# An attention block and an RWKV block on one chip: idle products in fp32, a folded weight read twice as wide, two small products side by side, and a new order around the gates and the second normalisation

## The chip, the cores and the metric

The kernel runs on the 8 cores of one Trainium2 chip. The batch of 32 samples is split, 4 samples to a core; the cores don't talk to each other. A time is the device time of the slowest core in microseconds (us). The engines of a core are TensorE (PE: products; its weight loads are shown apart as PEld), VectorE (DVE), ScalarE (ACT), GpSimd (POOL) and SyncE (SP), which issues most transfers.

## The reference

Everything is fp32. Input `x` is [32, 64, 256]; the context is [32, 64, 256]. First a cross-attention block, then an RWKV block:

```python
# block 1: group norm over a whole sample, attention over the context, output projection, residual
xn = (x - mean(x)) * rsqrt(var(x) + 1e-5) * gamma + beta
q = Wq @ xn + bq;  k, v = split(Wkv @ context + bkv)          # 8 heads of 64
x = x + Wo @ (softmax(q.T @ k / 8) @ v) + bo
# block 2: layer norm, mixes with the token before, low-rank corrections
xa = ln(x); sx = before(xa) - xa
t = tanh((xa + sx * maa_x) @ maa_w1)                           # 5 groups of 32
xw, xk, xv, xr, xg = (xa + sx * (maa_j + t_j @ maa_w2_j) for each j)
w = exp(-exp(time_decay + tanh(xw @ decay_w1) @ decay_w2))
r, k, v = xr @ Wr.T, xk @ Wk.T, xv @ Wv.T;  g = silu(xg @ Wg.T)
# recurrence over 64 tokens, 32 heads of 8: out = r (u k v + s);  s = k v + w s
y = groupnorm_of_heads(out) * gn_w + gn_b
x = x + (y * g) @ Wo.T
xc = ln(x);  xk2, xr2 = mixes of xc with the token before
x = x + sigmoid(xr2 @ fWr.T) * (relu(xk2 @ fWk.T) ** 2 @ fWv.T)
```

## The kernel before, in words

Each engine has one program, written out by hand; engines wait for each other on semaphores. A core's 4 samples of 64 tokens are 256 rows, held as two tiles of 128 partitions (`X`).

**Start.** VectorE clears a tile `idle`; TensorE runs idle products on it (`keep_clock`, L147: 128x512, bf16, into an unused bank) while `x` is loaded, and again between the small products of the group norm. Parameters of the attention come in three parts; the last (645 floats a partition: `wv`, `wo`, biases, identity) is issued by SP as its fourth transfer (L380), and SP waits for it before it issues the shift, the state and the parameters of block 2 (L383 to L385). Query and key weights are folded into one matrix (L658), value and output weights into another (L772: for each of 4 pairs of heads, each half of the rows twice, once for each half of the output partitions: 16 products of 64x64). ScalarE copies the result into `wz` (L620).

**Attention.** 16 units (sample, pair of heads): scores L713, negated row maximum L456 on DVE, exponentials with sums L588 on ACT, normalisation L400 on POOL, 16 transposes L737, copies L486 and L613, product with the values L757.

**Block 2, mixing.** Low-rank products L249 give four groups in 128 rows and the fifth, `g`, in 32 rows of its own. The corrections of w, k, v, r are products with 32 rows each, at row offsets 0, 32, 64 and 96 (L1295); that of `g` (`mix_g`, L1303) is two products that both read rows 0 to 31, one for each half of the channels, into banks 0 and 1.

**Recurrence.** 16 steps, one for each half of the channels `c` and position `t` in a head's key. For a step, TensorE spreads a row of v over its head (`spread_v`, L1380, two banks in turn), DVE multiplies by k (L1065; four steps go over ACT L1213 and POOL L954) and scans over tokens (L1074), POOL multiplies by r (L975), TensorE sums over t (`sum_rs`, L1393, in groups of four steps). In TensorE's and DVE's tables `BETWEEN`, other work stands behind a given step: on TensorE `mix_g` behind step 2's spread, and the gate's two products (`project_gate`, L1280) at steps 12 and 13; on DVE the own part (L1041) at 9 and 12. Spread n + 2 is issued at step n.

**Group norm and gates.** ACT takes tanh of each gate product (L1217), the squares of y (L1236), loads a table (L1248), then logarithm and exponential of the variance (L1241, L1244), which TensorE forms (`variance`, L1411). `yd` (L1082, L1087) goes into the output product (L1449, L1452).

**Second normalisation and channel mix.** DVE adds the residual (L1113), takes statistics (L172, L174), ACT forms the inverse deviation (L179, L182), DVE normalises (L187), TensorE transposes (L195) behind 8 idle products for the first tile and 7 for the second, ACT and DVE apply the affine step (L1258, L1125), DVE takes differences (L1136) and mixes (L981), then come the products L1465, L1472 and L1479 and the output.

Of the kernel before, what the change touches and what calls it, by code (L numbers as in the profile page):

```python
# [14 lines left out]
BF16 = mybir.dt.bfloat16  # L15
ACT = mybir.ActivationFunctionType
# [26 lines left out]
           ("wv", HP * CC), ("wo", HP * CC), ("bv", HP), ("bo", 1), ("ident", P)]  # L43
FIELDS = [*[(n, CT) for n in VECTORS],
          ("maa_w1", CT * MAA * MD), ("maa_w2", C), ("maa_w2g", C), ("decay_w1", CT * DD), ("decay_w2", C),
# [65 lines left out]
class Shared:  # L111


    def __init__(self, nc, es, sb, sem):
        self.psum = es.enter_context(nc.psum_tensor("psum", [P, 8 * 512], FP32))
        self.banks = [self.psum[:, b * 512:(b + 1) * 512] for b in range(8)]
        self.params = sb("params_sb", [P, WIDTH])
        self.X = sb("X", [P, PAIRS, C])
        self.ident = sb("ident", [P, P])
        self.eps = sb("eps", [P, 1])  # L120
        self.idle = sb("idle", [P, 512], BF16)
        self.shift = sb("shift_sb", [P, 2, CT, B])
# [21 lines left out]
    def keep_clock(self, nc, bank, n):  # L144

        for _ in range(n):
            nc.tensor.matmul(bank[:, :], self.idle[:, 0:P], self.idle[:, :], start=True, stop=True)  # L147


class Norm:  # L150
# [18 lines left out]

    def moments(self, nc, dve, X, j):  # L170

        nc.vector.bn_stats(self.stat[:, j, :], X[:, j, :]).then_inc(self.stats_done, 1)  # L172
        dve.wait_ge(self.stats_done, j + 1)
        nc.vector.bn_aggr(self.mom[:, j, :], self.stat[:, j, :]).then_inc(self.moments_done, 1)  # L174
# [68 lines left out]
def low_products(nc, pe, shared, pair, low_banks):  # L243

    maa_w1 = shared.par("maa_w1", CT)
    for bank, cols in zip(low_banks, (slice(0, P), slice(P, P + MD))):
        for ci in range(CT):
            pe.wait_ge(shared.low_input, CT * pair + ci + 1)
            ins = nc.tensor.matmul(bank, maa_w1[:, ci, cols], shared.xx[:, ci, pair * P:(pair + 1) * P],  # L249
                                   start=ci == 0, stop=ci == CT - 1)  # L250
        ins.then_inc(shared.low_product, 1)


def attention(nc, sb, sem, shared, dram):
# [9 lines left out]
    wq, wk, wv, wo = (par0(n, HP, CC) for n in ("wq", "wk", "wv", "wo"))  # L264
# [154 lines left out]
    def vector(dve):  # L419
        nc.vector.memset(shared.idle[:, :], 0.0).then_inc(idle_set, 1)  # L420
# [221 lines left out]
    def tensor(pe):  # L642
        pe.wait_ge(idle_set, 1)
        shared.keep_clock(nc, turned[1], 10)
# [4 lines left out]
        shared.keep_clock(nc, turned[1], 2)  # L649
# [3 lines left out]
        shared.keep_clock(nc, turned[1], 2)  # L653
# [11 lines left out]
        shared.keep_clock(nc, turned[1], 2)  # L665
# [145 lines left out]
def low_banks_of(shared, pair):  # L811

    first, second = ((2, 3), (7, 6))[pair]
    return shared.banks[first][:, 0:P], shared.banks[second][0:MD, T:T + P]


def rwkv(nc, sb, sem, shared, dram):
# [16 lines left out]
    low2 = sb("low2", [MD, T])  # L834
# [143 lines left out]
    def vector(dve):  # L978
# [111 lines left out]
        for c in range(CT):  # L1090
# [6 lines left out]
                   7: [lambda: ruk(1)], 9: [lambda: own_part(0)], 12: [lambda: own_part(1)]}  # L1097
# [76 lines left out]
    def scalar(act):  # L1174
# [102 lines left out]
    def tensor(pe):  # L1277
# [138 lines left out]
        shared.keep_clock(nc, banks[5], 9)  # L1416
# [10 lines left out]
        for n in range(VRING):  # L1427
# [4 lines left out]
                   9: [lambda: sum_ruk(1)], 10: [lambda: add_own(0)], 12: [lambda: project_gate(0)],  # L1432
                   13: [lambda: project_gate(1)]}
# [7 lines left out]
        variance(0)  # L1441
        add_own(1)
# [11 lines left out]
        shared.keep_clock(nc, banks[4], 8)  # L1454
        N2.turn(nc, pe, turn2[0], ident, [0])
        shared.keep_clock(nc, banks[4], 7)
# [70 lines left out]
def pack0(inputs):  # L1527
# [15 lines left out]
    f = {"wq": tiles(l0("Wq")), "wk": tiles(l0("Wkv")[:HP * P]), "wv": tiles(l0("Wkv")[HP * P:]),  # L1543
# [7 lines left out]
def pack(inputs):  # L1551
# [9 lines left out]
    f = {"maa_w1": tiles(l1("maa_w1")), "maa_w2": l1("maa_w2")[:4].reshape(P, C), "maa_w2g": padded(l1("maa_w2")[4]),  # L1561
# [37 lines left out]
```

## Time and profile before

| what | value |
|---|---|
| median of 3 runs | 116.34 us (116.19 to 119.48) |
| the profiled execution's own time | 116.79 us |
| its span, slowest core (7) | 114.8 us (cores: 114.2 to 114.8) |
| busy: PE / DVE / ACT / POOL | 103.8 / 87.4 / 69.4 / 45.7 us |
| chain of waits: PE / DVE / ACT | 65% / 17% / 8% of the span |
| idle products L147 | 40 of 128x512 bf16, 12.0 us busy |

The profiled execution is 0.45 us above the median; 2.0 us of its time lie outside the span. The page names what an engine did and for how long; the chain names what set the end, followed back from the last instruction. TensorE's products are shown as records, two for each fp32 product. The records of one engine overlap a little in the timeline, so durations along a path are best read in the chain.

### The profile page before, as it was taken

The numbers are of one execution on the slowest core, as the hardware profiler recorded it, in microseconds if no ns is written. First come the engines' busy times: TensorE is split into PE (matmuls) and PEld (weight loads), VectorE is DVE, ScalarE is ACT, GpSimd is POOL, SyncE is SP. The second block draws the span as 40 slices with busy tenths as digits, with TensorE's granted clock in tenths as the row PEclk, the third lists the DMA queues.
The fourth block names the chain that finished last, engine by engine and source line by source line (L and its number), as shares of the span: only waits on it lengthen the run. The fifth ranks groups of instructions, "written<-read, shape, count | busy, mean of one in ns | idle before, by whom it ended". The sixth has DMA issues, their size and how long they took to land.

```text
span 114.8 us, 2647 instructions; the slowest of 8 cores (114.2 to 114.8 us)
## 1 busy us (share of the span) xinstructions
PE 103.8 (90%) x934; PEld 67.1 (58%) x934; DVE 87.4 (76%) x216; ACT 69.4 (60%) x214; POOL 45.7 (40%) x93
## 2 busy tenths in 40 slices
PE   5999997999999999999887997989999699699990
PEld 2257755666646665666545654766785465344980
DVE  0337685878787789898686689999979999598852
ACT  3016698889988998899797956152152106823830
POOL 0001066283556656388558000023949995000000
PEclk9999999999999999999999999999999999999999
DMA  2991999800000000000000000000000000000002
GB/s 58 238 185 38 230 352 319 314 12 6 0 3 6 0 0 3 6 0 0 9 0 0 0 6 0 0 0 3 0 0 0 0 6 0 0 0 0 0 0 91
DMA packets 1980, 5.40 MB, mean 47 GB/s; under 512 B 432, under 2 KB 1584, under 8 KB 1840
## 3 DMA queue, kind: packets, MB, share of 16 engines
q1 hardware_dynamic: 1680, 4.91, 15.4%
q10 hardware_dynamic: 288, 0.33, 1.1%
q8 instruction: 7, 0.11, 0.4%
q14 instruction: 5, 0.04, 0.1%
HBM read 4.98 MB, written 0.26 MB: 46 GB/s over the span
## 4 chain that ended last, share of the span: by engine, by line
PE 65%; DVE 17%; ACT 8%; issue 4%; DMA 3%; DVEq 0%; ACTq 0%
PE psum L713 13%; PE psum L757 12%; PE psum L737 8%; PE psum L147 5%; PE psum L1380 4%; PE psum L693 3%; DMA X<-x_dram 3%; DVE xj L1002 3%; ACT probs L588 3%; PE psum L683 3%; PE psum L1280 3%; DVE s L1074 3%; PE psum L1465 2%; DVE xj L994 2%; DVE a L1065 2%
## 5 line engine op out<-in xcount | busy, mean ns | idle before, releaser
L400 POOL TENSOR_SCALAR probs<-probs,recip 128x256 f32<-128x256 f32 x63 | 29.2, 482 | 23.6 <-DVE recip L462 23.5
L588 ACT ACTIVATE probs<-psum,neg_max 128x256 f32<-128x256 f32 x64 | 29.9, 482 | 0.0
L456 DVE TENSOR_REDUCE neg_max<-psum 128x4 f32<-128x1024 f32 x16 | 19.5, 1218 | 2.4 <-PE psum L713 2.4
L713 PE MATMUL psum<-cd,qq 64*128 64x256 f32 x128 | 17.9, 395 | 0.7 <-ACT probs L588 0.6
L757 PE MATMUL psum<-pT,z 128*64 128x256 f32 x128 | 17.2, 391 | 1.3 <-DVE pT L486 1.3
L757 PEld LDWEIGHTS psum<-pT,z 128*64 128x64 f32 x128 | 8.2, 136 | 9.3 <-issue 4.8
L588 ACT ACTIVATION_READ_ACCUMULATOR probs<-psum,neg_max 128x1 f32 x64 | 13.6, 212 | 0.0
L737 PEld LDWEIGHTS psum<-ident,probs 64*128 64x128 f32 x256 | 9.5, 138 | 6.6 <-issue 6.1
L147 PE MATMUL psum<-idle 128*128 128x512 bf16 x40 | 12.0, 445 | 1.2 <-DVE idle L420 1.2
L713 PEld LDWEIGHTS psum<-cd,qq 64*128 64x128 f32 x128 | 12.0, 186 | 1.8 <-issue 0.7
L486 DVE COPY pT<-psum 128x512 f32<-128x512 f32 x16 | 10.9, 682 | 2.2 <-PE psum L737 2.1
L737 PE MATMUL psum<-ident,probs 64*128 64x64 f32 x256 | 11.5, 228 | 0.8 <-DVE xa_time L473 0.5
L975 POOL TENSOR_TENSOR rs<-r,s 128x256 f32<-128x256 f32 x15 | 10.8, 734 | 2.9 <-ACT r L1196 2.0
L613 ACT COPY pT<-psum 128x512 f32<-128x512 f32 x16 | 9.4, 589 | 4.1 <-PE psum L737 4.0
L1074 DVE TENSOR_TENSOR_SCAN s<-psum,a 128x256 f32<-128x256 f32 x16 | 10.8, 686 | 0.4
L1380 PE MATMUL psum<-v,params_sb 128*128 128x256 f32 x32 | 9.8, 399 | 0.4 <-DVE a L1065 0.3
L147 PEld LDWEIGHTS psum<-idle 128*128 128x128 bf16 x40 | 4.2, 116 | 5.8 <-issue 2.2
L1380 PEld LDWEIGHTS psum<-v,params_sb 128*128 128x128 f32 x32 | 5.5, 189 | 3.1 <-DVE a L1065 1.6
L469 DVE TENSOR_SCALAR qq<-psum,qq_bias 128x256 f32<-128x256 f32 x8 | 3.7, 480 | 3.9 <-PE psum L683 3.9
L1280 PE MATMUL psum<-xj,params_sb 128*128 128x256 f32 x24 | 6.3, 383 | 0.0
L947 POOL TENSOR_TENSOR xj<-xj,xa_time 128x256 f32<-128x256 f32 x1 | 0.7, 682 | 13.5 <-DVE xj L1002 13.5
L1065 DVE TENSOR_TENSOR a<-psum,k 128x252 f32<-128x252 f32 x12 | 4.9, 407 | 1.1 <-PE psum L1380 1.0
(144 smaller groups left out, 150.8 us busy)
## 6 DMA issues: line engine op xcount, KB each, us to landing
params_sb<-params_dram SPq DMA_DIRECT2D x1, 3408.0 KB, 14.3
cd<-ctx_dram SPq DMA_DIRECT2D x2, 256.0 KB, 6.6
params_sb<-params_dram SPq DMA_DIRECT2D x1, 322.5 KB, 7.0
params_sb<-params_dram ACTq DMA_DIRECT2D x1, 260.0 KB, 5.3
X<-x_dram SPq DMA_DIRECT2D x1, 256.0 KB, 3.9
out_dram<-X SPq DMA_DIRECT2D x2, 128.0 KB, 1.7
params_sb<-params_dram ACTq DMA_DIRECT2D x1, 65.0 KB, 3.6
state_sb<-state_dram SPq DMA_DIRECT2D x1, 32.0 KB, 3.3
```

The costliest lines, as they stand in the source:

```text
L147: nc.tensor.matmul(bank[:, :], self.idle[:, 0:P], self.idle[:, :], start=True, stop=True)
L400: nc.gpsimd.tensor_scalar(row, row, recip[:, s, n:n + 1], 1.0, ALU.mult, ALU.mult)\
L456: nc.vector.tensor_reduce(neg_max[:, g % 2, :], both_scores(g), mybir.AxisListType.X, ALU.max, negate=True)\
L486: nc.vector.tensor_copy(row_half(g, 1), blocks(turned[1])).then_inc(pT_by_dve, 1)
L588: nc.scalar.activation(probs[:, g % PROBS, h, q, :], scores(g, h)[:, q * C:(q + 1) * C], ACT.Exp, bias=neg_max[:, s, n:n + 1], accum_out=s ...
L713: ins = nc.tensor.matmul(scores(g, h)[:, q * C:(q + 1) * C], qq[HALF[h], m, v, q * P:(q + 1) * P], cd[HALF[h], m, :], start=True, stop=True)
L737: ins = nc.tensor.transpose(blocks(turned[r])[:, (h * QT + k) * QT + q, :], probs[rows, g % PROBS, h, q, k * P:(k + 1) * P], ident[rows, r ...
L757: ins = nc.tensor.matmul(acc[m % 2][HALF[h]], z[:, m, k, 2 * v + h, :], pT[:, g % 2, h, k, :], start=v == 0 and k == 0, stop=v == HP - 1 a ...
L975: nc.gpsimd.tensor_tensor(rs[:, n % RING, :], r[:, c, :], s[:, n % RING, :], ALU.mult)\
L1074: nc.vector.tensor_tensor_scan(s[:, n % RING, :], factors.rearrange("p b l -> p (b l)"), a[:, n, :, :].rearrange("p b l -> p (b l)"), 0.0, ...
L1280: ins = nc.tensor.matmul(bank, w[:, ci, cols], src[:, ci, :], start=ci == 0, stop=ci == CT - 1)
L1380: nc.tensor.matmul(spread_bank(n), spread[:, t, :], v1[:, c, :], start=True, stop=True)\
```

## The change: what it does

1. The tile `idle` is fp32 instead of bf16 (set in two pieces), and each batch of n idle products of 512 bf16 columns becomes one to three fp32 products with a quarter of the columns in all: 10 become 256 + 512 + 512, 2 become 256, 9 become 512 + 512 + 128, 8 become 512 + 512, 7 become 512 + 384.
2. The value fold has `wv` with its columns twice, so that 8 products of 64 rows by 128 output partitions replace 16 of 64x64. The third part of the parameters grows from 645 to 901 floats a partition.
3. `maa_w1` has the columns of `g` twice, so that its low product has 64 rows, the second 32 a copy; `maa_w2g` holds the second half of the channels in rows 32 to 63. The two products of `mix_g` read rows 0 to 31 and 32 to 63. The parameters of block 2 shrink by 64 floats a partition.
4. TensorE's gate products move from steps 12 and 13 to 11 and 12, DVE's second own part from 12 to 11; `add_own(1)` now stands ahead of `variance(0)`.
5. DVE takes the second tile's statistics ahead of the first tile's normalisation and aggregates them behind it; ACT forms both inverse deviations ahead of its first affine step, and loads the table for tanh behind its first Relu, no longer ahead of both.

```diff
-        self.idle = sb("idle", [P, 512], BF16)
+        self.idle = sb("idle", [P, 512])
...
-        for _ in range(n):
-            nc.tensor.matmul(bank[:, :], self.idle[:, 0:P], self.idle[:, :], start=True, stop=True)
+        for n in columns:
+            nc.tensor.matmul(bank[:, 0:n], self.idle[:, 0:P], self.idle[:, 0:n], start=True, stop=True)
...
-            for h, copy in HALF_PAIRS:
-                ins = nc.tensor.matmul(z_fold[h][HALF[copy], v, :], wv[HALF[h], v, :], wo[HALF[h], v, :],
+            for h in range(2):
+                ins = nc.tensor.matmul(z_fold[h][:, v, :], wv_twice[HALF[h], v, :], wo[HALF[h], v, :],
...
             for c in range(CT):
-                nc.tensor.matmul(g_mix_bank[c], maa_w2g[0:MD, tile(c)], low2[:, :], start=True, stop=True)\
+                rows = slice(c * MD, (c + 1) * MD)
+                nc.tensor.matmul(g_mix_bank[c], maa_w2g[rows, :], low2[rows, :], start=True, stop=True)\
...
-                   7: [lambda: ruk(1)], 9: [lambda: own_part(0)], 12: [lambda: own_part(1)]}
+                   7: [lambda: ruk(1)], 9: [lambda: own_part(0)], 11: [lambda: own_part(1)]}
...
-                   9: [lambda: sum_ruk(1)], 10: [lambda: add_own(0)], 12: [lambda: project_gate(0)],
-                   13: [lambda: project_gate(1)]}
+                   9: [lambda: sum_ruk(1)], 10: [lambda: add_own(0)], 11: [lambda: project_gate(0)],
+                   12: [lambda: project_gate(1)], 15: [lambda: add_own(1), lambda: variance(0)]}
...
-        variance(0)
-        add_own(1)
         sum_rs(NS // GROUP - 1)
...
         residual(1)
+        dve.wait_ge(S["residual_added"], 2)
+        N2.statistics(nc, X, 1)
         N2.normalise(nc, dve, X, 0)
-        dve.wait_ge(S["residual_added"], 2)
-        N2.moments(nc, dve, X, 1)
+        N2.aggregate(nc, dve, 1)
...
         N2.inverse_std(nc, act, shared.eps, 0)
+        N2.inverse_std(nc, act, shared.eps, 1)
         affine(0, 0)
-        N2.inverse_std(nc, act, shared.eps, 1)
...
-        act.preload_act_table(ACT.Tanh)
         for b in range(TT):
             act.wait_ge(S["key_product"], b + 1)
             nc.scalar.activation(kk[:, b, :], key_bank[b], ACT.Relu).then_inc(S["key_relu"], 1)
+            if b == 0:
+                act.preload_act_table(ACT.Tanh)
```

TensorE, from the second sum over positions to the last one, before (`v` rows are spreads, `xj` rows a gate product each, `rs` rows sums over positions, `own` the own part, `sq` the variance):

```order
L1393 MATMUL psum<-rs,params_sb 32x256 x4
L1380 MATMUL psum<-v,params_sb 128x256 x2
L1280 MATMUL psum<-xj,params_sb 128x256 x2
L1380 MATMUL psum<-v,params_sb 128x256
L1280 MATMUL psum<-xj,params_sb 128x256 x2
L1393 MATMUL psum<-rs,params_sb 32x256 x4
L1411 MATMUL psum<-sq,params_sb 128x256
L1399 MATMUL psum<-own,params_sb 128x256
L1393 MATMUL psum<-rs,params_sb 32x256 x4
```

The same place in the change:

```order
L1405 MATMUL psum<-rs,params_sb 32x256 x4
L1392 MATMUL psum<-v,params_sb 128x256
L1291 MATMUL psum<-xj,params_sb 128x256 x2
L1392 MATMUL psum<-v,params_sb 128x256
L1291 MATMUL psum<-xj,params_sb 128x256 x2
L1392 MATMUL psum<-v,params_sb 128x256
L1405 MATMUL psum<-rs,params_sb 32x256 x4
L1411 MATMUL psum<-own,params_sb 128x256
L1423 MATMUL psum<-sq,params_sb 128x256
L1405 MATMUL psum<-rs,params_sb 32x256 x4
```

Each gate product now has one spread fewer ahead of it, the last two spreads stand behind a gate product each, and the own part changed places with the variance.

VectorE, the second normalisation up to the first difference, before:

```order
L1113 TENSOR_TENSOR X<-psum,X 128x256
L187 TENSOR_SCALAR xh_channel<-X,mom_channel,rstd_channel 128x256
L172 BN_STATS stat_channel<-X 128x6
L174 BN_AGGR mom_channel<-stat_channel 128x2
L1125 TENSOR_SCALAR xa_channel<-psum,params_sb 128x2x64
L1136 TENSOR_TENSOR sx_channel<-xa_channel 128x2x128
```

The same place in the change:

```order
L1122 TENSOR_TENSOR X<-psum,X 128x256
L171 BN_STATS stat_channel<-X 128x6
L193 TENSOR_SCALAR xh_channel<-X,mom_channel,rstd_channel 128x256
L175 BN_AGGR mom_channel<-stat_channel 128x2
L1135 TENSOR_SCALAR xa_channel<-psum,params_sb 128x2x64
L1146 TENSOR_TENSOR sx_channel<-xa_channel 128x2x128
```

The second tile's statistics moved ahead of the first tile's normalisation; the rest kept its order.

## Rows read from the trace of the kernel before

**Rows 1.** The page's head and its row of the granted TensorE clock by slice (tenths of full speed)

```profile
span 114.8 us, 2647 instructions; the slowest of 8 cores (114.2 to 114.8 us)
...
PEclk9999999999999999999999999999999999999999
```

**Rows 2.** The chain of waits, start of the attention (start us, us, engine, written tile, line)

```profile
12.04 0.62 PE psum L772 x32
...
15.39 0.59 ACT z L606
...
21.34 0.68 PE psum L737 x16
```

**Rows 3.** Timeline, start (start us, busy us, engine, line, operation, tiles, count [idle before <- releaser])

```profile
1.19 4.45 PE L147 MATMUL psum<-idle 128*128 128x512 bf16 x10 [1.19 <-DVE idle L420]
...
9.70 0.29 POOL L389 COPY ident<-params_sb 128x128 f32<-128x128 f32 x1 [9.25 <-DMA params_sb<-params_dram]
...
12.08 1.23 DVE L456 TENSOR_REDUCE neg_max<-psum 128x4 f32<-128x1024 f32 x1 [0.42 <-PE psum L713]
```

**Rows 4.** Busy time by engine in one stretch (us, PE, PEld, DVE, ACT, POOL, granted clock, DMA share, GB/s)

```profile
5.80:9.60 3.80, 3.62 (x60) 2.12 (x60) 1.88 (x9) 1.13 (x4) 0.00 (x0) 1.00 0.79 155
```

**Rows 5.** The page's list of DMA issues (KB, us from issue to landing)

```profile
params_sb<-params_dram SPq DMA_DIRECT2D x1, 3408.0 KB, 14.3
```

**Rows 6.** The chain of waits, recurrence over the steps

```profile
81.50 1.06 PE psum L1303 x4
...
92.19 0.57 PE psum L1393 x8
92.76 1.06 PE psum L1380 x4
...
94.68 0.43 PE psum L1380 x2
95.11 0.88 PE psum L1280 x4
...
96.69 1.28 ACT L1248
```

**Rows 7.** Timeline, same stretch and the mixing products ahead of it

```profile
66.51 0.73 PE L1295 MATMUL psum<-low,params_sb 32*128 32x128 f32 x16
...
84.52 0.42 DVE L1065 TENSOR_TENSOR a<-psum,k 128x252 f32<-128x252 f32 x1 [0.74 <-PE psum L1380]
...
94.80 0.39 DVE L1065 TENSOR_TENSOR a<-psum,k 128x252 f32<-128x252 f32 x1
...
95.84 0.39 DVE L1065 TENSOR_TENSOR a<-psum,k 128x252 f32<-128x252 f32 x1
...
96.72 0.70 PE L1411 MATMUL psum<-sq,params_sb 128*128 128x256 f32 x2 [0.18 <-ACT sq L1236]
```

**Rows 8.** The chain of waits, end of the kernel

```profile
102.54 1.73 PE psum L147 x8
...
104.54 1.51 PE psum L147 x7
...
106.33 1.02 PE psum L1465 x8
```

**Rows 9.** Timeline, second normalisation

```profile
103.64 0.41 DVE L187 TENSOR_SCALAR xh_channel<-X,mom_channel,rstd_channel 128x256 f32<-128x256 f32 x1 [0.29 <-ACT rstd_channel L182]
103.96 0.42 DVE L172 BATCH_NORM_STATS2 stat_channel<-X 128x6 f32<-128x256 f32 x1
...
104.47 0.46 ACT L1258 ACTIVATE xa_channel<-psum,params_sb 128x128 f32<-128x128 f32 x1 [0.87 <-PE psum L195]
...
105.08 0.42 DVE L1136 TENSOR_TENSOR sx_channel<-xa_channel 128x256 f32<-128x256 f32 x1
105.14 0.20 ACT L182 ACTIVATE rstd_channel<-rstd_channel 128x1 f32<-128x1 f32 x1
...
105.89 0.20 PEld L195 LDWEIGHTS psum<-ident,xh_channel 128*128 128x128 f32 x2 [0.33 <-DVE xh_channel L187]
```

More of the change, by code:

```diff
@@ L42 @@
 FIELDS0 = [("block", P), ("gamma", 1), ("beta", 1), ("wq", HP * CC), ("wk", HP * CC), ("bq", 2 * HP),
-           ("wv", HP * CC), ("wo", HP * CC), ("bv", HP), ("bo", 1), ("ident", P)]
+           ("wv", HP * 2 * CC), ("wo", HP * CC), ("bv", HP), ("bo", 1), ("ident", P)]
 FIELDS = [*[(n, CT) for n in VECTORS],
-          ("maa_w1", CT * MAA * MD), ("maa_w2", C), ("maa_w2g", C), ("decay_w1", CT * DD), ("decay_w2", C),
+          ("maa_w1", CT * (MAA + 1) * MD), ("maa_w2", C), ("maa_w2g", P), ("decay_w1", CT * DD), ("decay_w2", C),
           *[(n, CT * C) for n in SQUARES],
@@ L142, in par, with keep_clock @@
         return v.rearrange("p (a b) -> p a b", a=dims[0]) if dims else v
-    def keep_clock(self, nc, bank, n):
-        for _ in range(n):
-            nc.tensor.matmul(bank[:, :], self.idle[:, 0:P], self.idle[:, :], start=True, stop=True)
+    def keep_clock(self, nc, bank, *columns):
+        for n in columns:
+            nc.tensor.matmul(bank[:, 0:n], self.idle[:, 0:P], self.idle[:, 0:n], start=True, stop=True)
 class Norm:
@@ L168, in __init__, with statistics, aggregate, moments @@
         self.diff_done = sem("diff_done_" + name)
-    def moments(self, nc, dve, X, j):
+    def statistics(self, nc, X, j):
         nc.vector.bn_stats(self.stat[:, j, :], X[:, j, :]).then_inc(self.stats_done, 1)
+    def aggregate(self, nc, dve, j):
         dve.wait_ge(self.stats_done, j + 1)
         nc.vector.bn_aggr(self.mom[:, j, :], self.stat[:, j, :]).then_inc(self.moments_done, 1)
+    def moments(self, nc, dve, X, j):
+        self.statistics(nc, X, j)
+        self.aggregate(nc, dve, j)
     def inverse_std(self, nc, act, eps, j):
@@ L245, in low_products @@
     maa_w1 = shared.par("maa_w1", CT)
-    for bank, cols in zip(low_banks, (slice(0, P), slice(P, P + MD))):
+    for bank, cols in zip(low_banks, (slice(0, P), slice(P, P + 2 * MD))):
         for ci in range(CT):
@@ L262, in par0 @@
         return t.rearrange("p (a b) -> p a b", a=dims[0]) if dims else t
-    wq, wk, wv, wo = (par0(n, HP, CC) for n in ("wq", "wk", "wv", "wo"))
+    wq, wk, wv_twice, wo = (par0(n, HP) for n in ("wq", "wk", "wv", "wo"))
     bq, bv, block = par0("bq", HP, 2), par0("bv"), par0("block")
@@ L419, in vector @@
     def vector(dve):
-        nc.vector.memset(shared.idle[:, :], 0.0).then_inc(idle_set, 1)
+        nc.vector.memset(shared.idle[:, 0:256], 0.0).then_inc(idle_set, 1)
+        nc.vector.memset(shared.idle[:, 256:512], 0.0).then_inc(idle_set, 1)
         nc.vector.memset(shared.eps[:, :], EPS).then_inc(eps_set, 1)
@@ L643, in tensor @@
         pe.wait_ge(idle_set, 1)
-        shared.keep_clock(nc, turned[1], 10)
+        shared.keep_clock(nc, turned[1], 256)
+        pe.wait_ge(idle_set, 2)
+        shared.keep_clock(nc, turned[1], 512, 512)
         pe.wait_ge(loaded0[0], 16)
@@ L648, in tensor @@
         nc.tensor.matmul(block_mean, block, moments[:, :, 0], start=True, stop=True).then_inc(gn_means, 1)
-        shared.keep_clock(nc, turned[1], 2)
+        shared.keep_clock(nc, turned[1], 256)
         pe.wait_ge(gn_offsets, 3)
         nc.tensor.matmul(block_var, block, spread[:, :], start=True, stop=True).then_inc(gn_vars, 1)
-        shared.keep_clock(nc, turned[1], 2)
+        shared.keep_clock(nc, turned[1], 256)
         pe.wait_ge(loaded0[1], 16)
@@ L664, in tensor @@
         ins.then_inc(bias_folded, 1)
-        shared.keep_clock(nc, turned[1], 2)
+        shared.keep_clock(nc, turned[1], 256)
         def wait_taken(kind, n):
@@ L813, in low_banks_of @@
     first, second = ((2, 3), (7, 6))[pair]
-    return shared.banks[first][:, 0:P], shared.banks[second][0:MD, T:T + P]
+    return shared.banks[first][:, 0:P], shared.banks[second][0:2 * MD, T:T + P]
 def rwkv(nc, sb, sem, shared, dram):
@@ L833, in rwkv @@
     low1 = sb("low1", [P, T])
-    low2 = sb("low2", [MD, T])
+    low2 = sb("low2", [2 * MD, T])
     xj = [sb(f"xj{j}", [P, CT, T]) for j in range(MAA)]
@@ L1415, in tensor @@
         pe.wait_ge(shared.decay_zeroed, CT)
-        shared.keep_clock(nc, banks[5], 9)
+        shared.keep_clock(nc, banks[5], 512, 512, 128)
         N1.turn(nc, pe, turn1, ident, [1])
@@ L1453, in tensor @@
                 .then_inc(S["output_product"], 1)
-        shared.keep_clock(nc, banks[4], 8)
+        shared.keep_clock(nc, banks[4], 512, 512)
         N2.turn(nc, pe, turn2[0], ident, [0])
-        shared.keep_clock(nc, banks[4], 7)
+        shared.keep_clock(nc, banks[4], 512, 384)
         N2.turn(nc, pe, turn2[1], ident, [1])
@@ L1541, in by_head @@
         return tiles(full.reshape(HP * P, -1))
-    f = {"wq": tiles(l0("Wq")), "wk": tiles(l0("Wkv")[:HP * P]), "wv": tiles(l0("Wkv")[HP * P:]),
+    f = {"wq": tiles(l0("Wq")), "wk": tiles(l0("Wkv")[:HP * P]), "wv": np.repeat(tiles(l0("Wkv")[HP * P:]).reshape(P, HP, 1, CC), 2, 2).reshape(P, HP * 2 * CC),
          "bq": by_head(l0("bq")[:, None]), "wo": tiles(np.ascontiguousarray(l0("Wo").T)),
@@ L1559, in padded @@
         return full
-    f = {"maa_w1": tiles(l1("maa_w1")), "maa_w2": l1("maa_w2")[:4].reshape(P, C), "maa_w2g": padded(l1("maa_w2")[4]),
+    w1, w2g = l1("maa_w1"), l1("maa_w2")[4]
+    f = {"maa_w1": tiles(np.concatenate([w1, w1[:, 4 * MD:]], 1)), "maa_w2": l1("maa_w2")[:4].reshape(P, C),
+         "maa_w2g": padded(np.concatenate([w2g[:, 0:P], w2g[:, P:C]], 0)),
          "decay_w1": tiles(l1("decay_w1")), "decay_w2": padded(l1("decay_w2")), **constants()}
```

## The prediction, made before the change was run

> **What bounds the kernel now.** I read the cores first, then the page, then the chain of waits, then the timeline where the chain changes engines. The slowest core spans 114.8 us, the fastest 114.2, the granted clock of this one at full speed throughout [rows 1], so one core stands for all. The profiled execution took 116.79 us; the median is 116.34. I sum differences, and take them from the median.
>
> TensorE holds 65% of the chain. Four places matter. At the start the value fold stands between two groups of scores [rows 2]. In the recurrence `mix_g` stands between two spreads, and VectorE waits 0.74 us for the spread behind it [rows 7]. From the second sum over positions up to the second gate product TensorE is never without work, and ScalarE's tanh, square and table load hang on that product: it ends at 95.11 + 0.88 = 95.99, the table load starts at 96.69 [rows 6]. At the end the idle products are themselves in the chain, 1.73 us ahead of the first transposes and 1.51 ahead of the second [rows 8]: what VectorE does beside them is worth something only if it ends later than they do.
>
> **Idle products.** The first ten take 4.45 us, 0.445 each: the lower level, 1.2 GHz, though the row of the clock reads full. Later eight take 1.73, 0.216 each [rows 3, 8]. An fp32 product of 256 columns is two records, 0.43 us, as the spread at 94.68 [rows 6]; two bf16 products of 512 take 2 x 0.216 = 0.43. A quarter of the columns at four times the price is the same time: 10 (1280 columns), 2 (256), 9 (1152), 8 (1024) and 7 (896) all come out equal. 40 records become 26 and nothing gets shorter. The tile is cleared in two pieces, the second under the first product, long before `x` is there. Cost 0; bounds -0.05 and +0.05.
>
> **Value fold.** Before: 32 records in 0.62 us [rows 2]. Now 16 records with weights of 64 rows by 128 columns and 64 moving columns. The nearest rows are the 16 transposes of the same shape, at 21.34: 0.68 us [rows 2]. So half the records, each twice as long: about +0.05 for the fold itself. Against it, a change of tile shape costs something: `mix_g`, four records of 0.215, took 1.06 and not 0.86, and so did the two spreads behind the sum over positions [rows 6], 0.20 each time. The fold used to be 64x64 between scores of 64x128 and now has their shape, which saves part of 0.2 at either end. Gains are covered: the exponentials can't start before the row maximum ends at 12.08 + 1.23 = 13.31 [rows 3]. I take 0, between -0.15 and +0.25.
>
> Two rules of the Trainium skill pull apart here. "TensorE: Matmul & The Clock Gate" (LDWEIGHTS) says that a weight load takes the columns over 1.2 GHz whatever the rows, and (Part 3) that loads overlap products only in other row groups; an estimate from its figure is 107 ns a load, 8 loads in each half, 0.85 us, hence +0.23. The transposes, 0.68 for 16, are nearer to 80 ns, so the trace agrees only in part. "TensorEngine Tiling (Array Packing)" (Key Properties) says that changing the mode drains the engine, by which the new fold saves two drains.
>
> The third part of the parameters grows by 256 x 128 x 4 bytes, 128 KB. At 3408 KB in 14.3 us [rows 5] that is 0.54 us; it lands at about 10.25, not 9.70 [rows 3], and the fold wants it at 12.04: 1.8 us of cover left. The shift, the state and the large part behind it on SP move by the same 0.5 us and are wanted only in the middle of the attention. Cost 0.
>
> **`mix_g`.** Before 1.06 us: two products of 0.43 one behind the other, and 0.20 for the shape [rows 6]. Both read rows 0 to 31. Now one reads rows 0 to 31 and the other 32 to 63, into different banks. That such products run side by side is seen at L1295: 16 records of 128 columns at four row offsets take 0.73 [rows 7], where one behind the other they would take 16 x 0.107 = 1.7. So 1.06 becomes 0.63: -0.43. The second half's inputs cost nothing, since a product's time goes by its moving columns and ACT's tanh by its 128 columns. Does the gain arrive? VectorE's step 5 waits 0.74 us for TensorE there, at 84.52 [rows 7], so all 0.43 reaches it. Behind it the chain is VectorE's up to its first own part, which TensorE waits for; POOL's inputs come from the same spreads and move along. I take -0.43, bounds -0.43 and 0.
>
> **Gates.** Before, TensorE ran from 92.76: shape 0.20, spreads 13 and 14 (0.86), gate 0 (0.86), spread 15 (0.43), gate 1 (0.88), end 95.99. Now one spread less lies ahead of gate 1: it ends at 95.56, the table load ends 0.43 earlier, at 96.69 + 1.28 - 0.43 = 97.54. Spread 14 now ends at 92.76 + 0.20 + 0.43 + 0.86 + 0.43 = 94.68, and its multiplication begins at 94.80 [rows 7]: covered. Spread 15 ends at 95.54 + 0.43 = 95.97, and its multiplication began at 95.84: 0.15 late. That moves the last scan and the last `rs` by 0.15, not the end, for the last sum has to wait for the variance: sum over positions 0.57 [rows 6] to 96.54, own part 0.20 + 0.43 to 97.17, variance 0.43 to 97.60. Before, the variance's product (96.72 + 0.70 [rows 7]) lay under the table load; now the two end together. The logarithm moves from 97.97 to about 97.62: -0.36. What is late next is this pair. Bounds -0.43 and 0. VectorE's own part trades places with a scan and costs nothing.
>
> **Second normalisation.** VectorE was idle 0.29 us ahead of the normalisation at 103.64; statistics of 0.42 now fill that [rows 9], so it ends at most 0.13 later, at 104.18. The idle products end at 102.54 + 1.73 = 104.27: covered. ScalarE now has both inverse deviations ahead of its first affine step (104.47), in the old order 105.34 - 104.93 = 0.41 for the second pair. It can start that pair only when the aggregate is there, near 104.3, so the affine step begins near 104.7, and the difference at 105.08 moves by 0.1 to 0.25. The second normalised tile moves with it: transposes loaded at 105.89 now near 106.0 to 106.1, while the idle products end at 104.54 + 1.51 = 106.05. So no gain is possible here, and +0.05 is likely; bounds 0 and +0.25. The table for tanh takes 1.28 us [rows 6] and now runs behind the first Relu; the second Relu waits for a receptance product and a key product, the latter alone 1.02 [rows 8], which hides it. Cost 0.
>
> **Sum.** 0 + 0 - 0.43 - 0.36 + 0.05 = -0.74. From the median 116.34 that is 115.6; from the profiled execution 116.05.
>
> **Rivals.**
> - *The gain of `mix_g` is lost*: the halves don't run side by side, or another wait takes its place. For it: POOL is close behind in the recurrence. Against: L1295, and 0.74 of wait. Time 115.6 + 0.43 = 116.0. Chance 0.10.
> - *The gates give nothing*: spread 15 is later than I work out and the end goes by VectorE's last scan. 115.6 + 0.36 = 116.0. For it: a margin of 0.05 between two paths. Chance 0.12.
> - *The fold is slower*: weight loads of 128 columns don't overlap in a half. A record streams its 64 columns in 54 ns (0.215 us for 256 [rows 6]); if half of that isn't hidden, 8 records in each half add 8 x 27 ns = 0.2: 115.8. Chance 0.07. By the Trainium skill's rule on LDWEIGHTS, named above, it would come out so.
> - *ScalarE's new order decides the end*: +0.25 in place of +0.05, 115.8. Chance 0.08.
> - *Slower than before: the fp32 idle products don't bring TensorE to full speed by 5.8 us.* Its place is the group norm and the first folds, where TensorE is busy 3.62 us of 3.8 [rows 4]. At half speed that would take up to 3.6 us more: 119.2. It decides from a delay of about 0.8 us on, since each us of delay costs nearly one, against a gain of 0.74. For it: the first ten bf16 products ran at half speed to their end [rows 3], so the rise comes just behind them. Against: the engine is busy for the same time, and from there on it holds the upper level on fp32 work alone. Chance 0.03.
>
> My forecast has the rest, 0.60. The likeliest time is **115.6**. The rivals at 115.8 and 116.0 lie inside a range up to 116.2; below, full gains of gates (-0.07), fold (-0.15) and shapes, and 0.2 for the scatter of the median, give 115.1. Outside remain the clock and half of what combines two losses.
>
> A measurement of this kernel can tell about 2% from no change, 2.3 us. All cases but the clock's lie within it: faster by over 2% would need 114.0. So faster 0.01, same 0.96, slower 0.03.
>
> **What would show it.** Right: L1303's successor takes about 0.63 in the chain; VectorE's wait at step 5 falls from 0.74 to about 0.3; the second gate product ends 0.43 earlier against the first own part; the table load and the variance end within 0.1 of each other; the last idle products still stand in the chain ahead of both transposes. Wrong: the same products above 0.9; a wait of VectorE for a spread at steps 14 or 15 beyond 0.2; the fold above 0.8; ScalarE's affine step in the chain at the end; idle products of twice the length after 6 us.

## The result, and the profile after

The change takes 116.30 us (median of 21 runs) against 116.52 (21 runs of the kernel before, next to them); the ratio is 0.9976, 95% interval 0.9965 to 0.9987. So it is faster by 0.28 us (0.15 to 0.41), where 0.74 was forecast, and 116.3 lies just outside the range of 115.1 to 116.2. The profiled execution went from 116.79 to 116.17 us. In some runs of nearly every kernel here a core loses 3 us or more, mostly at the start; ratios leave those runs out, medians don't.

The page's head of the change, and its row of the clock:

```profile
span 114.4 us, 2588 instructions; the slowest of 8 cores (113.7 to 114.4 us)
...
PE 104.1 (91%) x904; PEld 68.8 (60%) x904; DVE 87.6 (77%) x217; ACT 69.2 (61%) x214; POOL 45.7 (40%) x93
...
PEclk9999999999999999999999999999999999999999
```

The slowest core is 0.4 us shorter than in [rows 1], at the same clock, with 904 TensorE records (934 before). Spans hold when `x` lands and how long the output's transfers take, and both scatter. So I use one more measure, **the path**: from the start of the group norm's variance product to the start of the last row of VectorE's timeline (the last additions into `X`), median of the 8 cores of a profiled execution. It is 105.01 us before and 104.69 after. The one program profiled twice gave 104.32 and 104.33, and changes that leave the path alone (the trim and the padding below) move it by 0.02 at most. Its pieces, from the timelines:

| stretch | before | change | difference |
|---|---|---|---|
| variance product to first query product | 2.49 | 2.67 | +0.18 |
| first query product to `bias_out` (holds the fold) | 4.09 | 4.21 | +0.12 |
| `mix_g` to VectorE's first own part | 8.67 | 8.25 | -0.42 |
| own part to the first logarithm of the variance | 7.88 | 7.53 | -0.35 |
| logarithm to first residual | 3.94 | 4.00 | +0.06 |
| first residual to first transposes | 2.17 | 2.25 | +0.08 |
| the rest, seven stretches | | | 0.02 or less each |

**The start.** The chain of waits of the change (start, us, engine, written tile, line):

```profile
1.19 4.64 PE psum L147 x6
...
7.42 0.54 PE psum L147 x2
...
9.15 0.63 PE psum L147 x2
...
12.18 0.88 PE psum L781 x16
13.06 0.92 PE psum L722 x8
...
15.65 0.59 ACT z L613
```

The same places in the kernel before; the fold's own row and that of `z` are in [rows 2]:

```profile
7.46 0.45 PE psum L147 x2
...
9.10 0.54 PE psum L147 x2
...
12.66 1.06 PE psum L713 x8
```

Two of the three small idle batches stand on the path, and each is 0.09 us longer. The timelines show the same of the one behind the variance product, before and in the change:

```profile
7.32 0.59 PE L147 MATMUL psum<-idle 128*128 128x512 bf16 x2
7.28 0.68 PE L147 MATMUL psum<-idle 128*128 128x256 f32 x2
```

The fold went from 0.62 to 0.88; the scores behind it from 1.06 to 0.92.

The first batch ends at 5.83, not 5.64, and stands in the chain where the transfer of `x` stood. The path begins behind it and doesn't hold this. On a core where `x` is there early, the group norm's first product has to wait for the end of this batch. That product then starts at 5.43 us with bf16 idle products (cores 2, 3 and 6 before) and at 5.61 or 5.62 with fp32 (cores 0 and 6 of the change), 0.18 later. On a core where `x` comes late it costs nothing; how much of it reaches the time isn't shown.

**Recurrence and gates.** The chain of the change:

```profile
81.76 0.63 PE psum L1315 x4
...
94.51 0.86 PE psum L1291 x4
95.37 0.43 PE psum L1392 x2
95.81 0.57 PE psum L1405 x8
96.38 0.63 PE psum L1411 x2
97.00 0.45 PE psum L1423 x2
97.45 0.02 issue
97.47 0.48 ACT group_rstd L1251
...
98.40 0.24 ACT sq L1246
```

and its timeline (start us, busy us, engine, line, operation, tiles, idle before and who ended it):

```profile
84.35 0.42 DVE L1074 TENSOR_TENSOR a<-psum,k 128x252 f32<-128x252 f32 x1 [0.32 <-PE psum L1392]
...
96.09 1.28 ACT L1258 ACT_TABLE_LOAD   x1
```

`mix_g` takes 0.63, not 1.06 [rows 6], and VectorE waits 0.32 behind it, not 0.74 [rows 7]. The table load ends at 97.37, the variance product at 97.45, and the chain now comes through the product: these two changed places, 0.08 us apart. The logarithm starts at 97.47, 97.98 before. The chain of the kernel before, for this and for the end:

```profile
97.98 0.48 ACT group_rstd L1241
...
98.91 0.17 ACT sq L1236
...
104.27 0.27 PE psum L195 x2
```

**The end.** Chain and timeline of the change:

```profile
102.09 1.72 PE psum L147 x4
103.81 0.35 PE psum L201 x2
104.16 1.50 PE psum L147 x4
```

```profile
103.27 0.40 DVE L193 TENSOR_SCALAR xh_channel<-X,mom_channel,rstd_channel 128x256 f32<-128x256 f32 x1
...
103.72 0.20 PEld L201 LDWEIGHTS psum<-ident,xh_channel 128*128 128x128 f32 x2 [0.74 <-DVE xh_channel L193]
```

The normalised tile is there only at 103.67, and its weight load starts at 103.72 and takes 0.20. The idle products end at 103.81: they hide half of that load, no longer all of it, and the transposes take 0.35 in the chain (0.27 before).

### The profile page after: what moved, and what is told of

The parts are those of the page before. It is cut to its first block, busy times and chain, and to the rows that moved or that the text cites. A ratio compares the mean times of both kernels' runs of the same rounds, so it can differ in the third digit from the quotient of the medians.

```text
span 114.4 us, 2588 instructions; the slowest of 8 cores (113.7 to 114.4 us)
## 1 busy us (share of the span) xinstructions
PE 104.1 (91%) x904; PEld 68.8 (60%) x904; DVE 87.6 (77%) x217; ACT 69.2 (61%) x214; POOL 45.7 (40%) x93
## 4 chain that ended last, share of the span: by engine, by line
PE 72%; DVE 16%; ACT 6%; issue 4%; DVEq 0%; ACTq 0%
PE psum L722 13%; PE psum L766 13%; PE psum L147 10%; PE psum L746 8%; PE psum L1392 4%; PE psum L702 3%; DVE xj L1011 3%; PE psum L692 3%; ACT probs L595 3%; PE psum L1291 3%; DVE s L1083 3%; PE psum L1475 2%; DVE xj L1003 2%; DVE a L1074 2%; PE psum L1482 2%
## 5 line engine op out<-in xcount | busy, mean ns | idle before, releaser
L147 PE MATMUL psum<-idle 128*128 128x512 f32 (+3 forms) x26 | 12.7, 618 | 1.2 <-DVE idle L426 1.2
L147 PEld LDWEIGHTS psum<-idle 128*128 128x128 f32 x26 | 5.5, 233 | 4.5 <-issue 2.9
L1011 DVE SCALAR_TENSOR_TENSOR xj<-psum,params_sb,sx_time 128x128 f32<-128x128 f32 (+1 forms) x16 | 5.4, 375 | 0.1
```

The source lines that it names most:

```text
L147: nc.tensor.matmul(bank[:, 0:n], self.idle[:, 0:P], self.idle[:, 0:n], start=True, stop=True)
```

## The experiments

**One part at a time** (before, with one of the five numbered items alone).

> The kernel before with the change's third part alone (the two products of mix_g in different rows). Theory A (each part's effect adds up, and the start of the changed kernel lost what is missing): 0.43 us faster, all of it still there at the first own part and at the end; mix_g 0.63 us in the chain, VectorE's wait at step 5 near 0.3 us; the start as before. Rival B (the gain of the recurrence is given back later by another wait): under 0.2 us faster at the end.

> The kernel before with the fourth part alone (gate products at steps 11 and 12, own parts). Theory A: 0.28 us faster: the logarithm of the variance 0.34 earlier against the first own part, 0.06 of it lost ahead of the second variance. Rival B (the two gains hold only together, or neither arrives): under 0.1 us.

> The kernel before with the first part alone (idle products in fp32). Theory A (an fp32 product behind a gap takes 0.70 us and not 0.59, since its second record waits for its own weight load; two such batches stand on the path of the start): 0.18 us slower, from the variance's product of the group norm to the first query product 2.67 us in place of 2.49, nothing at the end of the kernel. Rival B (the idle products cost nothing, what the start lost comes from the larger transfer): 2.49 us there, same time.

> The kernel before with the second part alone (value fold of 8 products, larger third part of the parameters). Theory A (the fold's weight loads or its stream bound it at 55 ns a record, and only part of that comes back from the tile shape): first query product to the bias product 4.20 us in place of 4.09, 0.11 us slower. Rival B (the transfer, which lands 0.5 to 1.3 us later, delays everything at the start): more than 0.2 us slower, with a wait of TensorE for a transfer ahead of a fold.

> The kernel before with the fifth part alone (order of the second normalisation on VectorE and ScalarE, place of the table load). Theory A (the first transposes' weight load was hidden behind the idle products with 0.17 us to spare, and the normalisation ends 0.08 later): from the first residual to the first transposes 2.25 us in place of 2.17, first to second transposes unchanged at 1.78, so 0.07 us slower at the end. Rival B (the 0.08 seen in the changed kernel comes from its earlier parts): 2.17.

| kernel | path (before 105.01) | its own stretch | median, us | ratio, 95% |
|---|---|---|---|---|
| `mix_g` alone | 104.60 | -0.42 | 116.22 | 0.9945 (0.9923 to 0.9967) |
| gates alone | 104.73 | -0.35, +0.06 behind | 117.78 | 1.0045 (1.0003 to 1.0087) |
| idle products alone | 105.21 | +0.18 | 116.75 | 0.9992 (0.9964 to 1.0020) |
| fold alone | 105.10 | +0.12 | 116.70 | 0.9986 (0.9947 to 1.0025) |
| second normalisation alone | 105.07 | +0.07 | 119.22 (4 runs) | none |

The five differences of the path, -0.41, -0.28, +0.20, +0.09 and +0.06, add up to -0.34; the whole change gives -0.32: within 0.02 the parts don't interact on the path. But the gates shorten it by 0.28 and take more time; their rival (under 0.1 us) didn't come on the path, and yet the gain isn't in the time. That is a different matter, taken up last. The idle products and the fold alone can't be told from no change by their times; their costs are read from the path.

**Idle products back in bf16**, all else as in the change:

```diff
...
-        shared.keep_clock(nc, turned[1], 256)
+        shared.keep_clock(nc, turned[1], 2)
...
-        shared.keep_clock(nc, banks[4], 512, 512)
+        shared.keep_clock(nc, banks[4], 8)
```

> The changed kernel with its idle products as before, bf16 and in the old numbers. Theory A: the start gets its 0.18 us back (variance's product of the group norm to the first query product 2.49 us), the rest as in the changed kernel, so 0.46 us faster than before. Rival B (what the start lost comes from the transfers): 2.67 us as in the changed kernel.

Path 104.50, variance to query 2.49; 115.91 us, ratio 0.9931 (0.9909 to 0.9954), 4 runs. On the path it beats the change by the 0.18 that the two fp32 batches cost. By the ratios it is 0.5 us ahead of the change, more than the path holds; the end of the first batch lies outside the path, but that it makes up the rest isn't shown.

**Small idle batches in shorter pieces**, two fp32 products of 128 columns in place of one of 256:

> The changed kernel with the three small idle batches of the start as two fp32 products of 128 columns in place of one of 256: same columns, four records in place of two. Theory L (each record waits for its own weight load of 0.15 to 0.19 us where the stream ahead is shorter): each batch about 0.15 us longer, variance's product to first query product near 2.95 us. Theory O (an fp32 batch behind a gap costs 0.09 us once, whatever is in it): 2.67 us as in the changed kernel.

Variance to query is 2.69 (2.67 in the change), where a price for each record would give 2.85 or more. So fp32 costs about 0.09 once a batch. The two batches have in common what stands ahead of them: a wait, or the bias fold, whose products stream 2 columns each. Why a batch costs more there than behind a stream isn't shown. (The time of this run, 121.98 us, was made by core 1, where `x` came late.)

**Twice the moving columns in the fold** (each product but the last of a half streams 128 columns where it has 64; the extra results are overwritten by the next product):

```diff
-                ins = nc.tensor.matmul(z_fold[h][:, v, :], wv_twice[HALF[h], v, :], wo[HALF[h], v, :],
+                ins = nc.tensor.matmul(z_fold[h][:, v:min(v + 2, HP), :], wv_twice[HALF[h], v, :], wo[HALF[h], v:min(v + 2, HP), :],
```

> The changed kernel with a value fold whose products stream 128 columns in place of 64 (the second half is overwritten by the next product; the last streams 64). Theory L (the fold is bound by its 16 weight loads, 0.055 us each): the fold still takes 0.88 us, at most 1.0. Theory S (it is bound by its stream, the two halves one behind the other, 0.054 us for 64 columns): 14 x 0.107 + 2 x 0.054 = 1.6 us.

Chain of this kernel (core 4, its slowest), and its weight loads:

```profile
11.90 0.88 PE psum L781 x16
11.64 1.00 PEld L781 LDWEIGHTS psum<-params_sb 64*128 64x128 f32 x16
```

The weight loads of the change (core 7):

```profile
11.92 1.00 PEld L781 LDWEIGHTS psum<-params_sb 64*128 64x128 f32 x16
```

Still 0.88 with nearly twice the columns, so the moving columns don't set the fold's time. The loads of one half follow each other every 0.11 us in both kernels, and 8 of them are 0.88: the fold goes by its weight loads, 55 ns a record over both halves. Why 16 transposes with weights of the same shape take only 0.68 [rows 2] stays open.

**Fewer idle products** (before, without the two behind the variance and the two behind the bias fold; and before with 7 and 6 ahead of the transposes, not 8 and 7):

> The kernel before without the idle batch behind the variance's product and without the one ahead of the first query product. Theory P (both stand on the path): the first query product starts 0.3 to 0.45 us after what it waits for now, bound by VectorE's first normalised tile, so variance's product to query product 2.15 to 2.3 us in place of 2.49. Rival C (TensorE's clock falls without them): products of the folds and of the first scores take twice as long, 1 us or more slower.

> The kernel before with 7 and 6 idle products ahead of the two transposes at the end, in place of 8 and 7. Theory P (the idle products bind there by 0.17 and 0.16 us): residual to first transposes unchanged in the records (2.17, they show the weight load), first to second transposes 1.6 in place of 1.78, and the last stretch unchanged: 0.2 to 0.35 us less from the residual to the end (9.9 in place of 10.2). Rival B (VectorE's normalisation binds as soon as the idle products are shorter): at most 0.1.

Busy time by stretch, core 1 of the first (columns as in [rows 4], the granted clock third from the end):

```profile
4.00:8.00 4.00, 3.08 (x44) 1.52 (x42) 1.45 (x7) 0.44 (x2) 0.00 (x0) 1.00 1.00 201
8.00:12.00 4.00, 3.56 (x34) 2.96 (x32) 2.54 (x9) 1.63 (x5) 0.29 (x1) 0.53 0.31 67
12.00:16.00 4.00, 4.00 (x50) 2.70 (x46) 1.71 (x2) 1.46 (x5) 0.00 (x0) 0.61 0.70 160
```

The stretch gets shorter (2.22, not 2.49), but on four of eight cores the granted clock then falls, here to 0.53 from 8 to 12 us, and comes back to 1.00 only behind 16; those cores end up to 3.1 us after the fastest (117.0 against 113.9). So both the forecast for the stretch and the rival, the fall of the clock, came, and the two batches are worth keeping. The second kernel left the path as it was (104.99; residual to transposes 2.17), where 0.2 to 0.35 us less was expected: one idle product less there is worth nothing, as its rival had it. Its time, 120.0 us, was made by core 7 alone, at a mean clock of 0.971.

**The two gains together**, `mix_g` and gates without the other three parts; and the same with fewer idle products at the start and ahead of the transposes:

> The kernel before with the third and fourth parts only (mix_g in two row groups, gates and own parts earlier); idle products, fold and second normalisation as before. Theory A (effects add up): mix_g's start to the first own part 8.25 us (before 8.67), own part to the logarithm 7.53 (7.88), logarithm to residual 4.00 (3.94), all else as before, so 0.71 us from the variance of the group norm to the end, a ratio near 0.994. Rival B (they share a wait): less than 0.5 us.

> The third and fourth parts of the change with the two changes of the idle products of the other two runs: no idle batch behind the group norm's variance and ahead of the first query product, 7 and 6 ahead of the last transposes; fold and second normalisation as before. Theory A (all effects add up): 0.71 + 0.25 + 0.25 = 1.2 us faster, ratio near 0.99. Rival C (fewer idle products let the clock fall in some executions): a median above that of the kernel with the third and fourth parts alone.

The path of the first is 104.32, the shortest, 0.69 below before. Its time is 117.17 us, ratio 1.0042 (1.0021 to 1.0062): slower than before. The second took 117.69 (1.0075), where 1.2 us less than before was expected: on three cores, where the clock held (0.996 to 1.000), the path is 104.03 to 104.07, but on others the mean granted clock goes down to 0.971.

**Where 1.2 us goes that the path doesn't hold.** In the profiled execution of the first, core 4 spans 115.0 us and the others 113.4 to 114.0. Its last VectorE instruction is early; the output's transfers are late. DMA of core 4 from 110 us on:

```profile
q1 hardware_dynamic: 288, 0.26, 13.0%
q8 instruction: 1, 0.02, 1.0%
issues: line engine op xcount, KB each, median us to landing
out_dram<-X SPq DMA_DIRECT2D x2, 128.0 KB, 2.9
```

and of core 3:

```profile
q1 hardware_dynamic: 288, 0.26, 12.5%
issues: line engine op xcount, KB each, median us to landing
out_dram<-X SPq DMA_DIRECT2D x2, 128.0 KB, 1.9
```

One more piece of the program (0.02 MB) is fetched on core 4 just then. Such late fetches (behind 104 us of the span) in every profiled execution:

| TensorE records | kernels | late fetches |
|---|---|---|
| 934 | before, three of its single parts, the two gains (twice), the change padded (below) | on 2 to 7 cores of 8 |
| 930, 932 | the two with fewer idle products | on 5 and on 2 |
| 928 or fewer | the other nine, the change among them | none |

They start near 109, between 111 and 112.5, or from 114.5 us on. Only the middle ones fall on the output's transfers, and a core with one ends 3.2 to 3.8 us after its last VectorE instruction instead of 2.1 to 2.4. The type of the idle products doesn't decide it: the change with bf16 idle products and the fold alone (918 records each) have them in bf16, and have no late fetch. To test the number of records, I took 10 away from the kernel with the two gains, gave 30 back to the change, and repeated the kernel with the two gains on the same chip as a control.

> The kernel before with mix_g side by side and the new gates, plus the three late batches of idle products in fp32 (the start and the three batches of two stay bf16): 924 records of TensorE, not 934. Own theory (with 930 records and more one more piece of the program is fetched near the end, and where that falls on the output's transfers the core ends 1.0 to 1.6 us later): no fetch behind 98 us on any core, cores above their median by 0.8 to 2.5 us under 4% (28% without the trim), median core near 113.8, time 115.8, ratio to before near 0.993. Rival (the long cores come from the gates' new order, or from the start): still 20 to 28% of long cores and 117.1 us.

> The same program as mixg_gates, again, as the control on this chip: own theory 20 to 28% of the cores 0.8 to 2.5 us over the median core, with a late fetch on some cores and a long output transfer just where that fetch falls between about 111 and 113 us; time 117.1. Rival (the earlier result was that chip's or the start's): under 6% of long cores, time 115.9.

> The change with its TensorE records brought back from 904 to 934 in bf16 idle products (26 of 196 columns at the start, 9, 8 and 7 of 512 later), about the same time in each batch. Own theory: fetches behind 98 us come back on some cores, long cores rise from 3% towards 20%, time rises from 116.3 by 0.3 to 1.0 us, at an unchanged path of 104.5 to 104.7 us. Rival (the number of records has no part in it): no late fetch, 3% long cores, 116.1 to 116.4.

> The kernel before with the three late batches of idle products in fp32 alone: 924 records. Path unchanged, 105.0 us. Own theory: no late fetch; as before has only 2 to 4% of cores long by the fetch, its time stays within 0.3 us of before, or falls by at most that. Rival (late fp32 batches cost 0.05 to 0.1 us each, as behind a gap): path 105.1 to 105.3, time up by 0.1 to 0.3.

The trim's edit (`keep_clock32` is fp32, as in the change), and the core of the padding (`keep_clock16`: 26 bf16 products of 196 columns, and 9, 8 and 7 of 512 in the late batches):

```diff
-        shared.keep_clock(nc, banks[5], 9)
+        shared.keep_clock32(nc, banks[5], 512, 512, 128)
...
-        shared.keep_clock(nc, banks[4], 8)
+        shared.keep_clock32(nc, banks[4], 512, 512)
...
-        shared.keep_clock(nc, banks[4], 7)
+        shared.keep_clock32(nc, banks[4], 512, 384)
```

```diff
-        shared.keep_clock(nc, turned[1], 256)
+        shared.keep_clock16(nc, turned[1], 26, 196)
...
-        shared.keep_clock(nc, turned[1], 512, 512)
...
```

| kernel | records | path | cores 0.8 to 2.5 us above the kernel's median core | median, us | ratio, 95% |
|---|---|---|---|---|---|
| the two gains | 934 | 104.32 | 26 of 96 | 117.17 | 1.0042 (1.0021 to 1.0062) |
| the same again | 934 | 104.33 | 21 of 96 | 116.88 | 1.0006 (0.9985 to 1.0026) |
| with the trim | 924 | 104.34 | 1 of 96 | 115.85 | 0.9918 (0.9902 to 0.9934) |
| the change | 904 | 104.69 | 0 of 168 | 116.30 | 0.9976 (0.9965 to 0.9987) |
| the change, padded | 934 | 104.69 | 23 of 80 | 117.50 | 1.0056 (1.0027 to 1.0086) |
| gates alone | 934 | 104.73 | 17 of 96 | 117.78 | 1.0045 (1.0003 to 1.0087) |
| `mix_g` alone | 934 | 104.60 | 0 of 96 | 116.22 | 0.9945 (0.9923 to 0.9967) |
| fold alone | 918 | 105.10 | 5 of 96 | 116.70 | 0.9986 (0.9947 to 1.0025) |
| before, beside the trim | 934 | 105.01 | 5 of 216 | 116.73 | |

The same path with 10 records fewer is 1.0 us faster. The change with 30 more is 0.9 us slower by the ratios (1.2 by the medians, which were not taken side by side). A core can also be long without a late fetch, as the fold alone has five such cores and its trace no late fetch; so the link of fetch and length rests on the profiled cores. In the profiled executions nine cores had a fetch between 111 and 112.5 us, and these nine, and no other, had the long transfers. Core 0 of the padded change from 105 us on:

```profile
q8 instruction: 1, 0.02, 1.0%
issues: line engine op xcount, KB each, median us to landing
out_dram<-X SPq DMA_DIRECT2D x2, 128.0 KB, 2.9
```

The kernel before, trimmed alone, has the path 105.00 and no late fetch: late idle batches in fp32 cost nothing. Its time (6 runs, median 119.62, lowest 116.39) gives no comparison.

Two things stay open. Why the late fetch comes at one of three moments, and why, with 934 records, the new gates have 18 to 29% of long cores and the old ones 0 to 3%, isn't settled. And that it is TensorE's program that is fetched is read only from the number of records that goes with it.

## Why the prediction was right or wrong

- **Idle products: wrong, and the first of the two steps that failed.** "A quarter of the columns at four times the price is the same time", 0 with bounds of 0.05. It holds for a batch behind a stream of products (1.72 us, 1.73 before; trimmed before: nothing). It fails for a batch behind a wait or behind products of 2 columns: +0.09 each, two of them, +0.18, in every kernel with fp32 batches there (2.67 to 2.69 us from variance to query) and in none with bf16 (2.49). The trace of the kernel before had held the hint: an fp32 product behind a wait is busy for 0.70 us in the timeline [rows 7], and the bf16 batch behind the variance product, of the same streaming time, only for 0.59. The first batch also ended 0.19 later, outside the path, where the prediction had the same end.
- **Value fold: wrong in its size.** I took 0 in bounds of -0.15 to +0.25; it is +0.12. This is the second step that failed. The mechanism had both halves: the scores behind it gained 0.14 (1.06 to 0.92), as the saved change of shape said, but the fold itself grew by 0.26 and not by 0.05. I had taken the transposes, 0.68, as the nearest rows. The estimate from the Trainium skill's "TensorE: Matmul & The Clock Gate" (LDWEIGHTS), 0.85, was nearer to the measured 0.88, and the kernel with twice the moving columns shows that weight loads set it; for the transposes the same estimate is too high. The sign that I had named for a wrong term, the fold above 0.8, came. With the Trainium skill's rule in "TensorEngine Tiling (Array Packing)" (Key Properties), that a change of mode drains the engine, the 0.14 agrees in direction. Its cover, which I named, wasn't there: the path does not go by the row maximum but by TensorE, which has scores, bias products and the first value product (L702) behind the fold; `z`, which waits for them, starts at 15.65, before at 15.39 [rows 2].
- **The bigger transfer:** cost 0, as forecast. The copy of the identity, which waits for it, starts at 10.17 (median of the 8 cores), 9.64 before: 0.53 later, 0.54 forecast. The cores scatter widely, 9.53 to 11.40; on core 7 it is 11.03, 1.33 later than on core 7 before. The fold starts there at 12.18, so on that core the cover was thinner than the 1.8 us that I wrote, and enough.
- **`mix_g`:** -0.43 forecast, -0.42 measured, alone and in the change; the product, the wait and the pieces behind it are as forecast.
- **Gates:** -0.36 forecast, -0.35 measured at the logarithm; table load and variance product within 0.1. What I left out is 0.06 behind it: ScalarE's second square takes 0.24 in the chain where it took 0.17; why isn't shown.
- **Second normalisation:** +0.05 forecast, +0.08 measured. Its place was wrong: I expected ScalarE's affine step to move, and called the normalisation covered by the idle products with 0.09 us to spare. I had left out the weight load of 0.20 that follows it; that load lost its cover.
- **The sum:** -0.74 against -0.32 on the path: 0.18 idle products, 0.12 fold, 0.06 the square, 0.03 normalisation, and 0.02 and 0.01 that `mix_g` and the gates gave less. The time of 115.6 missed by 0.7 us: 0.42 by these, 0.18 because 116.34 was the median of three runs where 21 give 116.52, 0.10 because the medians differ by 0.22 and the path by 0.32.
- **Rivals:** none of the four that cost part of the gain came as stated. The fold's (weight loads that don't overlap in a half, chance 0.07) had the right mechanism: priced at 0.2, it was 0.26 in the fold, of which 0.14 came back in the scores. Alone it would have left the time at 115.8, inside the range. The rival on the slow side, a clock that doesn't rise on fp32 work, didn't occur; that too few idle products let it fall is shown.
- **What the forecast didn't hold at all** is the late fetch. It doesn't explain the miss: the change has no such fetch in its trace and no such long core, and the kernel before only 2%. But with the records of before the new gates would have brought long cores to 18 to 29%. The change keeps its 0.28 us because its idle products and its fold, which lengthen the path by 0.30, also took 30 records out of the program; with them back it is slower than before (1.0056). That was not foreseen, and is luck. Ten fewer, in places where they cost nothing, do it better: the two gains and the trim take 115.85 us, ratio 0.9918 (0.9902 to 0.9934), below both kernels.

## What to carry to other kernels

Price a product by where it stands: one behind a gap or behind very short products costs more than one in a stream, so exchange idle products only in batches that run on from longer work. When you judge whether a wait is covered, count the weight load that follows it too. One core's trace is not enough for the landing of a transfer: compare the medians of the cores. When the path of a kernel gets shorter and its time longer, look at what lies outside the path: how long the last transfers take on each core, and what else the DMA queues carry at that moment. Where weights are as wide as the moving columns or wider, count the loads.

## What the hardware showed that I had not expected

- A fetch of 0.02 MB of program beside the output's transfers (2 x 128 KB) goes with an end of the core that is 1.0 to 1.6 us later; with ten TensorE records fewer, of 934, no such fetch was seen.
- With two of the small idle batches of the start left out, the granted clock of four of eight cores fell, to 0.53 on average from 8 to 12 us on core 1.
- One fp32 idle batch behind a wait or behind products of 2 columns costs 0.09 us more than bf16 of the same streaming time, whether it has 2 or 4 records; behind a stream of products it costs the same.
- 16 fp32 products of 64x128 weights in two halves take 0.88 us with 64 and with (nearly all) 128 moving columns alike, their loads 0.11 us apart in each half; 16 transposes with weights of that shape take 0.68.
- 128 KB more in a transfer of the start, on 8 cores at once, landed 0.53 us later by the medians of the cores, as the rate of the large transfer [rows 5] gave it; core by core the difference is 0.19 to 1.79 us.
